# Sorting leftovers of a graph network: three small stages become errands inside the node pass

**Profile.** The page is one execution under the profiler, slowest core; times in us unless marked ns, Lnnn a source line. Parts: engine busy times, 40 slices in busy tenths (PEclk is TensorE's granted clock), DMA queues, the critical chain, the costliest instruction groups (busy, mean ns, idle before and its releaser), DMA issues. The chain is left out here.

```text
span 2366.0 us, 24950 instructions
## 1 busy us (share of the span) xinstructions
PE 1691.0 (71%) x7509; PEld 1178.1 (50%) x7509; DVE 1420.2 (60%) x3866; ACT 767.5 (32%) x1351; POOL 807.8 (34%) x631
## 2 busy tenths in 40 slices
PE   3661029999999999995245449999599959994333
PEld 2450026777777777774123226555355535553223
DVE  4892566777777777753477747654266627874222
ACT  0010026667676776761111115444111101111000
POOL 0006214444444444430644351100531042312776
PEclk9995559999999999996555569999799979997667
DMA  4002014444444444431434331211321121111322
GB/s 115 0 0 64 14 72 172 163 176 166 180 178 165 168 175 174 168 131 32 118 107 124 96 116 45 71 45 36 111 85 63 45 80 52 60 46 43 125 87 75
DMA packets 94784, 233.32 MB, mean 99 GB/s; under 512 B 26180, under 2 KB 52149, under 8 KB 88758
## 3 DMA queue, kind: packets, MB, share of 16 engines
q1 hardware_dynamic: 72268, 175.44, 20.6%
q0 software_dynamic: 22400, 56.46, 8.2%
HBM read 92.21 MB, written 142.02 MB: 99 GB/s over the span
## 5 line engine op out<-in xcount | busy, mean ns | idle before, releaser
L1979 PE MATMUL PS<-xs,big 128*128 128x512 f32 x640 | 286.6, 602 | 0.0
L948 POOL TENSOR_TENSOR xs<-xs,bias_b 128x1024 f32<-128x1024 f32 (+1 forms) x40 | 92.7, 2317 | 393.6 <-ACT xs L451 393.6
L1979 PEld LDWEIGHTS PS<-xs,big 128*128 128x128 f32 x640 | 121.1, 194 | 138.5 <-issue 138.4
L469 PE MATMUL PS<-ident,big 128*128 128x128 f32 x400 | 65.9, 319 | 164.1 <-DMA big<-H_d,srec 116.0
L496 PE MATMUL PS<-hT,wr 128*128 128x512 f32 (+1 forms) x400 | 179.3, 591 | 3.1 <-ACT hT L1640 2.2
L1106 PE MATMUL PS<-w,hT 128*128 128x272 f32 x632 | 162.5, 401 | 10.4 <-ACT hT L1041 10.4
L487 PE MATMUL PS<-wr,h 128*128 128x256 f32 x628 | 145.0, 384 | 23.3 <-ACT h L1062 23.3
L1118 PE MATMUL PS<-w1t,h 128*128 128x256 f32 x628 | 148.4, 379 | 0.6 <-ACT h L1041 0.6
L469 PEld LDWEIGHTS PS<-ident,big 128*128 128x128 f32 x400 | 55.4, 165 | 179.3 <-DMA big<-H_d,srec 120.0
L487 PEld LDWEIGHTS PS<-wr,h 128*128 128x128 f32 x628 | 116.0, 190 | 46.2 <-issue 32.0
L1697 PE MATMUL PS<-big,xs 128*128 128x512 f32 x320 | 139.0, 592 | 0.0
(11 more groups left out here) (287 smaller groups left out, 3565.6 us busy)
## 6 DMA issues: line engine op xcount, KB each, us to landing
xt_d<-xh SPq DMA_DIRECT2D x39, 1056.0 KB, 3.9
xs<-in_x SPq DMA_DIRECT2D x39, 512.0 KB, 4.2
hn_d<-xh SPq DMA_DIRECT2D x39, 512.0 KB
yn_d<-xh SPq DMA_DIRECT2D x39, 512.0 KB, 3.0
out<-xs SPq DMA_DIRECT2D x39, 512.0 KB, 2.9
hn_d<-big SPq DMA_DIRECT2D x10, 512.0 KB, 4.8
hn_d<-h SPq DMA_DIRECT2D x10, 512.0 KB, 3.8
rt_d<-big SPq DMA_DIRECT2D x10, 512.0 KB
```

What stands on the lines that cost most here:

```text
L469: last = pe.transpose(ps[:, k * 512 + t * P:k * 512 + (t + 1) * P], r[:, k * P:(k + 1) * P], m.ident[:, :])
L948: pool.tensor_tensor(out, x, row.unsqueeze(1).to_broadcast([P, n, D]), ALU.add)\
L1979: last = pe.matmul(ps[:, z * 512:(z + 1) * 512], rT[g % 2][:, c * 512 + t * P:c * 512 + (t + 1) * P], wb[:, c * NB * D + z * 512:c * NB * ...
```

**Timings so far.**

| | us |
|---|---|
| median of 3 executions | 2367.66 (2367.23 to 2369.4) |
| profiled execution | 2367.68, span 2366.0 |
| PE busy | 1691.0 (71%) |
| DVE busy | 1420.2 (60%) |
| ACT busy | 767.5 (32%) |
| POOL busy | 807.8 (34%) |
| stores of `out` by two neighbouring steps of the node pass | at 702.10 and 720.63 |

**Task.**

```python
edge_index = jnp.stack([src, dst])
h = jnp.maximum(_layernorm(x, axis=-1), 0.0)
x = x + _L0_gnn_ref(h, edge_index, edge_attr_64, W, W_edge, att_src, att_dst, att_edge, bias)
h = jnp.maximum(_layernorm(x, axis=-1), 0.0)
x = x + _L1_gnn_ref(h, L1_gnn_weight, src, dst, edge_type_8, edge_weight)
h = jnp.maximum(_layernorm(x, axis=-1), 0.0)
x = x + _L2_gnn_ref(edge_index, edge_type_8, h, comps, bases, roots, biases)
h = jnp.maximum(_layernorm(x, axis=-1), 0.0)
x = x + _L3_gnn_ref(h, W1, b1, W2, b2, edge_index)
return x

# in _L2: messages of one relation to one node are averaged
cnt = segment_sum(ones, edge_type * N + dst)
agg = segment_sum(x[src], edge_type * N + dst) / jnp.maximum(cnt, 1.0)
# in _L3: neighbours are averaged, with the edges taken the other way round
mean = segment_sum(x[dst], src) / jnp.maximum(segment_sum(ones, src), 1.0)
```

**Change tried.**

`records`, `counts` and `records_by_src` are no stages any more. Their work, and the scatter of the destination-order records from `small_weights`, is written as three generators, one for each of SP, POOL and DVE; each step of the node pass runs a generator to its next `yield`. POOL starts at step 0 and issues four scatters a step; SP and DVE start at step 11. The turns on PE between "edge along the partitions" and "edge along a row" become transfers of single elements (`by_edge`), 4 bytes each, 5,120 of them in a transfer; the source counts go through DRAM as well, where 40 small matmuls turned them. On DVE the errand of a step comes before `add(1, k - 1)`, on SP after the step's stores. The arithmetic is the same.

```diff
         @block.gpsimd
         def _(pool):
             pool.memset(bd, 0.0).then_inc(cleared, 1)
-            for k in range(ET):
-                pool.indirect_dma_start(
-                    m.rec_d[:, :], bass.IndirectOffsetOnAxis(ap=m.ranks[0][:, k:k + 1], axis=0),
-                    m.recs[0][:, RW * k:RW * k + RW], None).then_inc(moved, 16)
-            pool.wait_ge(moved, ET * 16)
...
-def records(nc, sem, m):
...
-def counts(nc, sem, m):
...
-def records_by_src(nc, sem, m):
...
 def nodes(nc, sem, m):
...
+    prev, nxt, keep, last, lastc, far, sel, valid, spot, cntc = (cuth(ET) for _ in range(10))
+    cnt, oh, mixes, ends = cuth(ET * R), cuth(ET * R), cuth(ET * R), cuth(4)
+    sA, sL, sF, sK = (m.big[:, k * EP:(k + 1) * EP] for k in range(4))
+    keep_next = m.big[0:R, 3 * EP + 1:4 * EP + 1]
+    kp, running = m.big[0:1, EP:2 * EP], m.big[0:1, 2 * EP:3 * EP]
...
+    def by_edge(row):
+        return row.rearrange("(t q) -> q t", q=P)
+
+    def errands_sp(sp):
+        for j, (rec_d, rec3, row_d, col) in enumerate(
+                ((m.rec_d, srec3, m.row_d, m.dstc), (m.rec2_d, srec32, m.row2_d, m.srcc))):
+            sp.wait_ge(moved[j], ET * 16)
+            sp.dma_start(rec3, rec_d.rearrange("(t q) c -> q t c", q=P)).then_inc(loaded[j], 16)
+            yield
+            sp.wait_ge(cleared, 1)
+            sp.wait_ge(cols[j], 1)
+            sp.dma_start(row_d[0:1, 0:1], ends[0:1, 0:1]).then_inc(wrote[j], 16)
+            sp.dma_start(row_d[0:1, EP + 1:EP + 2], ends[0:1, 1:2]).then_inc(wrote[j], 16)
+            sp.dma_start(by_edge(row_d[0, 1:EP + 1]), col[:, 1:ET + 1],
+                         allow_slow_non_contiguous=True).then_inc(wrote[j], 16)
+            if j == 0:
+                sp.dma_start(m.row_d[2:3, EP:EP + 1], ends[0:1, 2:3]).then_inc(wrote[0], 16)
+                sp.dma_start(by_edge(m.row_d[1, 0:EP]), m.relc[:, :],
+                             allow_slow_non_contiguous=True).then_inc(wrote[0], 16)
+            yield
+            sp.wait_ge(wrote[j], 80 if j == 0 else 48)
+            sp.dma_start(prev, by_edge(row_d[0, 0:EP]),
+                         allow_slow_non_contiguous=True).then_inc(back[j], 16)
+            sp.dma_start(nxt, by_edge(row_d[0, 2:EP + 2]),
+                         allow_slow_non_contiguous=True).then_inc(back[j], 16)
+            yield
+            sp.wait_ge(flags[j], 1)
+            sp.dma_start(by_edge(row_d[2 - j, 0:EP]), keep,
+                         allow_slow_non_contiguous=True).then_inc(kept[j], 16)
+            yield
+            sp.wait_ge(kept[j], 16)
+            if j == 0:
+                sp.wait_ge(cleared, 3)
+                sp.dma_start(m.big[0:R, 3 * EP:4 * EP + 1],
+                             m.row_d[2, 0:EP + 1].partition_broadcast(R)).then_inc(keeps, 16)
+                sp.dma_start(sL[0:R, :], m.row_d[1, 0:EP].partition_broadcast(R))\
+                    .then_inc(rel_in, 16)
+                for _ in range(10):
+                    yield
+        sp.wait_ge(counted_all, 1)
+        sp.dma_start(kp, m.row2_d[1:2, 0:EP]).then_inc(kp_in, 16)
+        yield
+        yield
+        sp.wait_ge(running_out, 1)
+        sp.dma_start(m.row2_d[2:3, 0:EP], running).then_inc(running_wrote, 16)
+        yield
+        sp.wait_ge(running_wrote, 16)
+        sp.dma_start(cntc, by_edge(m.row2_d[2, 0:EP]),
+                     allow_slow_non_contiguous=True).then_inc(running_in, 16)
+
+    def errands_pool(pool):
+        pool.memset(ends[:, 0:2], -5.0)
+        pool.memset(ends[:, 2:4], 0.0)
+        pool.iota(m.place[:, :], pattern=[[P, ET]], base=0, channel_multiplier=1).then_inc(cleared, 1)
+        for j, (rec_d, w) in enumerate(((m.rec_d, RW), (m.rec2_d, 8))):
+            for k in range(ET):
+                pool.indirect_dma_start(
+                    rec_d[:, :], bass.IndirectOffsetOnAxis(ap=m.ranks[j][:, k:k + 1], axis=0),
+                    m.recs[j][:, w * k:w * k + w], None).then_inc(moved[j], 16)
+                if k % 4 == 3:
+                    yield
+            if j == 0:
+                pool.wait_ge(moved[0], ET * 16)
+                pool.memset(sL[0:32, :], 0.0).then_inc(cleared, 1)
+                yield
+                pool.memset(sA[0:32, :], 0.0).then_inc(cleared, 1)
+                yield
+
+    def errands_dve(dve):
+        link = Link(dve, side_own)
+
+        def flag(j, col, out):
+            dve.wait_ge(back[j], 32)
+            dve.tensor_tensor(keep, col[:, 1:ET + 1], prev, ALU.is_equal)
+            link(dve.tensor_tensor(last, col[:, 1:ET + 1], nxt, ALU.not_equal))
+            dve.sem_inc(flags[j], 1)
+            link(dve.tensor_scalar(far, last, -float(FAR), float(FAR), ALU.mult, ALU.add))
+            link(dve.tensor_tensor(lastc, last, col[:, 1:ET + 1], ALU.mult))
+            link(dve.tensor_tensor(out[:, :], lastc, far, ALU.add))
+
+        dve.wait_ge(loaded[0], 16)
+        dve.tensor_copy(m.dstc[:, 1:ET + 1], srec3[:, :, 1])
+        link(dve.tensor_copy(m.relc[:, :], srec3[:, :, 2]))
+        dve.sem_inc(cols[0], 1)
+        yield
+        yield
+        flag(0, m.dstc, m.posidx)
+        yield
+        dve.wait_ge(cleared, 1)
+        link(dve.tensor_scalar(valid, m.place[:, :], float(E), None, ALU.is_lt))
+        link(dve.tensor_tensor(by8(oh), m.iota[:, 0:R].unsqueeze(1).to_broadcast([P, ET, R]),
+                               bc(m.relc[:, :], R), ALU.is_equal))
+        link(dve.tensor_tensor(by8(oh), by8(oh), bc(valid, R), ALU.mult))
+        norm = m.srec[:, :].bitcast(F32).rearrange("p (t c) -> p t c", c=RW)[:, :, 3]
+        dve.tensor_tensor(by8(m.coef[0][:, :]), by8(oh), bc(norm, R), ALU.mult)
+        yield
+        yield
+        dve.wait_ge(cleared, 3)
+        dve.wait_ge(rel_in, 16)
+        link(dve.tensor_scalar(sA[0:R, :], sL[0:R, :], m.part[0:R, :], None, ALU.is_equal))
+        yield
+        dve.wait_ge(keeps, 16)
+        link(dve.tensor_tensor_scan(sF[0:R, :], sK[0:R, :], sA[0:R, :], 0.0, ALU.mult, ALU.add))
+        yield
+        link(dve.tensor_tensor_scan(sA[0:R, ::-1], keep_next[:, ::-1], sF[0:R, ::-1], 0.0,
+                                    ALU.mult, ALU.max))
+        yield
+        to_edge_major(dve, link, sA, sF, cnt)
+        dve.sem_inc(counted_all, 1)
+        yield
+        link(dve.tensor_tensor(mixes, oh, cnt, ALU.mult))
+        link(dve.tensor_reduce(sel, by8(mixes), AX_X, ALU.add))
+        link(dve.tensor_scalar(sel, sel, 1.0, None, ALU.max))
+        link(dve.reciprocal(sel, sel))
+        yield
+        for l in range(2):
+            to4 = m.coef[1 + l][:, :].rearrange("p (t b) -> p t b", b=NB)
+            comp = m.comps_b[:, l * R * NB:(l + 1) * R * NB].rearrange("p (r b) -> p b r", b=NB)
+            for b in range(NB):
+                link(dve.tensor_tensor(by8(mixes), by8(oh),
+                                       comp[:, b, :].unsqueeze(1).to_broadcast([P, ET, R]), ALU.mult))
+                link(dve.tensor_reduce(to4[:, :, b], by8(mixes), AX_X, ALU.add))
+                if b % 2:
+                    yield
+            dve.tensor_tensor(to4, to4, bc(sel, NB), ALU.mult)
+        dve.tensor_copy(spot, srec3[:, :, 5])
+        link(dve.tensor_copy(valid, srec3[:, :, 0]))
+        link(dve.tensor_scalar(far, spot, float(EP), None, ALU.is_lt))
+        for v, base in ((0, N), (1, N + EP)):
+            link(dve.scalar_tensor_tensor(lastc, spot, float(base), valid, ALU.add, ALU.subtract))
+            link(dve.tensor_tensor(lastc, lastc, far, ALU.mult))
+            link(dve.tensor_tensor(m.idx[v][:, :], lastc, valid, ALU.add))
+        yield
+        dve.wait_ge(loaded[1], 16)
+        link(dve.tensor_copy(m.srcc[:, 1:ET + 1], srec32[:, :, 0]))
+        dve.sem_inc(cols[1], 1)
+        yield
+        yield
+        flag(1, m.srcc, m.to_node)
+        yield
+        yield
+        yield
+        dve.wait_ge(kp_in, 16)
+        link(dve.tensor_tensor_scan(running, kp, m.onesf[0:1, 0:1].to_broadcast([1, EP]), 0.0,
+                                    ALU.mult, ALU.add))
+        dve.sem_inc(running_out, 1)
+        yield
+        yield
+        yield
+        dve.wait_ge(running_in, 16)
+        dve.reciprocal(m.inv[:, :], cntc)
+
+    SP_AT, POOL_AT, DVE_AT = 11, 0, 11
+
+    def go(errand, k, start):
+        if k >= start:
+            next(errand, None)
 
     nc.all_engine_barrier()
...
+            errand = errands_sp(sp)
             for k in STEPS:
...
                 if live(k - 1):
                     sp.wait_ge(tout, turn_no["y", k - 1])
                     store(m.yn_d, k - 1, yrow[(k - 1) % 2], ystored[(k - 1) % 2])
+                go(errand, k, SP_AT)
+            assert next(errand, "end") == "end"
...
+            errand = errands_pool(pool)
             for k in STEPS:
...
-                if 0 <= k < ET:
-                    pool.indirect_dma_start(
-                        m.rec2_d[:, :], bass.IndirectOffsetOnAxis(ap=m.ranks[1][:, k:k + 1], axis=0),
```

(123 more changed lines are left out.)

**Outcome.** Faster: a run takes 0.7% less time than it did.

The kernel takes 2352.54 us (median; 2342.95 to 2354.56) where it took 2367.23 in the same comparison: a ratio of 0.993, with a 95% interval of 0.9906 to 0.9955. It became 0.7% faster, by 15 us; 110 us had been forecast. The profiled execution took 2354.27 us, with a span of 2352.5.

A forecast was written before the change was run, and what follows sets the result against it. Where the change acts, the kernel was taken as bound by stages waiting for one another with PE idle. 2367.7 - 145 (saving) + 35 (node pass loss) = 2258 us, range 2230 to 2295 us.

The forecast's parts named there:

- The saving: Before and behind the node pass: removing both stretches lets node pass and gat start earlier, saving 104.6 and about 40 us, together 145.
- The loss in the node pass: Node pass: the work moved in was to cost 35 us, from 18, 10 and 7 us on DVE, its loads and transfers.
- POOL's four scatters a step fit in its idle time: Node pass, on POOL: the four scatters issued in each step were claimed to fit idle time, with nothing added for them.
- The 4-byte transfers: Node pass: transfers of 4-byte pieces, given 7 us together with DVE running slower beside POOL.
- slower DVE work: Node pass: DVE running slower beside POOL, given 7 us together with the 4-byte transfers.
- the two same-step loads: Steps 11 and 13: DVE waits for loads SP issues behind that step's stores, 8 to 12 us each, 10 over slack.
- The scans: Node pass, DVE: three scans of 10.8 us, each in one step, some 5.5 us over slack; about 18 with the transpose.
- the transposes: Node pass, DVE: the transpose between the scans adds 2 us, within the about 18 us.
- The way to the other side: Node pass: about a dozen 4-byte transfers over 15 us each hold shared queues; loss exceeds 145 us, kernel near 2380; slower 0.03.

**Why the prediction was wrong.**

- **The saving was right.** It was forecast that taking out the three stages and the scatter before them would bring 104.6 us ahead of the node pass and 40 us behind it. Measured: 104.9 and 40.2. Ends and starts of stages, read off a timeline, served well here. The second number had luck: `gat` was put at 1123 us in the kernel before and began its first transfer at 1125.36, and it began about as much later than forecast after the change, so the two errors cancel.
- **The loss in the node pass was put at 35 us and was 130.5.** Nearly all of the miss lies there.
- **The step that failed most: "POOL's four scatters a step fit in its idle time".** The sum put them at nothing. They do fit, but they were put ahead of two additions of POOL, and the time of those matters. This is the main cause of the small gain: with the same scatters issued behind the additions, one line moved, the kernel took 2294.94 us in place of 2352.54, 57.6 less. The scatters delay the additions so that both, and not only the second, run beside DVE's short scale computations; a DVE instruction of 0.16 us then takes 3.3 to 5.3 us and ends when POOL's second addition ends. ACT, and behind it PE, wait for those scales, and steps of 18.5 us become 21.4. The trace before had the warning: one such instruction took 2.24 us there and ended with POOL's addition.
- This standstill is what the Trainium skill, in "SBUF — State Buffer", section "Who interferes with whom", describes: a DVE instruction with two inputs in SBUF contends with a GpSimd (here POOL) instruction that reads SBUF, and the one that comes second blocks for the whole instruction. The trace agrees on who is held: the scale instructions and a scan, which have two such inputs, stood still (5.25 us in place of 0.16, 10.68 in place of 5.53), while DVE's statistics, with one, kept their 1.41 us beside an addition. On the order it agrees only in part: one instruction stood through both additions, and the instruction of 5.25 us and the scan had begun 0.56 and 0.66 us ahead of the first addition, while POOL was still issuing its last scatter. Whether that scatter held them until the addition began no run shows.
- **The 4-byte transfers were mis-sized.** With slower DVE work they had 7 us, and the two same-step loads 10 us. The step in which DVE reads the shifted rows took 48.2 us, 29.7 over, with DVE waiting 30.6 us. With the rows moved in 128 pieces of 160 bytes (which leaves out the sorted order) that step took 27.6 us, DVE waited 6.5 us, and the kernel took 2328.69 us, 23.9 less. The error was to price a transfer of 5,120 pieces of 4 bytes by one of as many pieces of 64 bytes, which took 4.6 us from issue to use: the small ones took 8.9 to 23.1 us to land and held back the stores behind them, one of which took 17.84 us to issue, so that the loads themselves were issued late. The wait for the other same-step load was sized right, 9.4 us where 8 to 12 were forecast, though its step was 9.8 us over and not 5.
- **The scans were mis-sized.** They and the transposes had 18 us in the sum, by the amount over DVE's idle time. The steps of the first two scans were 11.4 us over each, that of the transposes 7.6 and that of the last scan 9.0. Some of that is POOL's additions again: with the scatters behind them, the first two scan steps still took 26.1 us each, 7.6 over and not 5.5. DVE's idle time in a step is not one piece that a scan can fill: the addition behind the scan frees room that PE waits for. With the scans cut in halves, each half in a step of its own, the kernel took 2336.66 us, 15.9 less.
- **The way to the other side was named, but not as what would happen.** The prediction's worst case had 4-byte transfers that hold the queues. It did not have the additions of POOL, which cost over twice as much (57.6 against 23.9 us).
- With the scatters behind the additions, the larger pieces and the halved scans at once the kernel took 2259.77 us; 92.8 us of the 130.5 are thus traced to these three. That this is close to the 2258 forecast is chance: the forecast was for the change without these edits. What is left was not taken apart further by a run; by its steps it lies where DVE waits for a load that SP issues in the same step, in the halves of the scans and in the transposes.

**What to carry to other kernels.**

Work that fits into an engine's idle time must be looked at by what it pushes back: put it behind the last thing another engine meets or needs in that step, and not ahead of it. On POOL and DVE compare where their instructions overlap before and after a move; a short DVE instruction that ends with a POOL instruction is the mark. A filler should be small against the slack of one step, and a transfer should be priced by the size of its pieces and issued a step before its use.

**What the runs showed of the hardware.**

- While POOL adds two tiles from SBUF, a DVE instruction of 128x4 elements with two inputs in SBUF stands still: 5.25 us in place of 0.16, with its end 0.02 us after POOL's. In the kernel after, each of the 40 scale instructions of the node pass that took over 0.5 us ended within 0.04 us of the end of an addition. The other way round, a scatter issue on POOL that began while DVE's addition of two SBUF tiles ran took 1.96 us in place of 0.97 (at 400.02 us in the kernel after, ending 0.85 us after DVE's addition).
- 5,120 pieces of 4 bytes: the two loads of the shifted rows landed in 8.9 and 11.7 us and a write of such a row in 23.1; the same bytes in 128 pieces of 160: 2.7 us (median of the two loads) and 4.7. The issue of a store behind such writes on the same queue took 17.84 us, with the larger pieces 0.36.
- PE's granted clock is a second price of waits. In the step with the 23.1 us wait of PE it was 0.72 over the whole step, against 1.00 in the steps before the change: PE had no matmul from 529.05 to 552.14 us, and between 535 and 550 us the clock was 0.50, which is 1.2 in place of 2.4 GHz. This share was not measured by itself.
